# Two cross-attention layers and an MLP: a new order of work on every engine, other PSUM banks, one softmax tile moved to GpSimd

### What does this kernel compute?

```
# x: (2, 256, 256), xf: (2, 512, 256); 16 heads of 128, F = 1024, all f32
def block(x, xf, ln, wq, bq, wk, bk, wv, bv, wo, bo, bias_k, bias_v):
    h  = layer_norm(x, *ln)
    qh, kh, vh = heads(h @ wq + bq), heads(xf @ wk + bk), heads(xf @ wv + bv)
    kh, vh = concat([kh, bias_k]), concat([vh, bias_v])       # one learned key more
    w  = softmax(einsum('bqhk,bthk->bhqt', qh, kh) / sqrt(128))
    return x + einsum('bhqt,bthk->bqhk', w, vh).reshape(...) @ wo + bo
x = block(x, ctx, ...1)
x = block(x, ctx, ...2)
h = layer_norm(x, *ln_mlp)
return x + gelu(h @ w_fc1 + b_fc1) @ w_fc2 + b_fc2
```

### What does the change do?

The first step of a layer, the middle step and the last step each get a new list on every compute engine, and new bank tables; the first step becomes a function of its own. One tile in eight that ScalarE normalised is now normalised by GpSimd, and counted so. The standardised first half of the next layer norm is computed and transposed at the end of the last step, before both the second layer and the MLP (before, only ahead of the MLP). Instruction counts and shapes are otherwise the same. The core of the diff, with TensorE's and GpSimd's middle step in full, ScalarE's cut:

```diff
-S_BANKS = {"step": [0, 1, 3, 4, 1, 2, 5, 0], "last": [0, 1, 3, 4, 1, 2, 4, 5]}
+S_BANKS = {"first": [5, 4, 3, 2, 5, 0, 1, 3], "step": [0, 1, 3, 4, 1, 2, 5, 0], "last": [0, 1, 3, 4, 2, 3, 4, 5]}
...
+NORMS_ACT, NORMS_POOL = 3, 5
+ACT_TILES, POOL_TILES = [0, 1, 0, 3], [2, 3, 5, 0]
...
 # GpSimd, middle step
+            def step(pair, layer):
                 pool.wait_ge(k_filled, NK * (pair + 1))
                 split_wk(pair + 1)
                 pool.wait_ge(s_filled, NS * pair + 1)
                 split_wo(pair - 1)
-                normalise(pair, 0, [1])
-                moved_rest(pair - 1, layer, 2)
-                normalise(pair, 1, [1])
-                value_rest(pair, 0)
-                moved_rest(pair - 1, layer, 3)
-                value_rest(pair, 1)
-                normalise(pair, 2, [0, 1])
+                normalise(pair, 0, [0, 1])
+                normalise(pair, 1, [1])
+                moved_rest(pair - 1, layer, 2)
+                moved_rest(pair - 1, layer, 3)
+                value_rest(pair, 0)
+                normalise(pair, 2, [0])
+                value_rest(pair, 1)
+                normalise(pair, 2, [1])
                 next_wq(pair)
                 moved_rest(pair, layer, 0)
                 value_rest(pair, 2)
-                value_rest(pair, 3)
                 next_wv(pair)
+                value_rest(pair, 3)
...
 # ScalarE, head of the middle step
-                exponential(pair, 0, 0, "step", layer, first)
-                exponential(pair, 0, 1, "step", layer, first)
-                    round_o(pair - 1, 0, "step")
-                    round_moved(pair - 1, layer, 2)
+                round_moved(pair - 1, layer, 2)
+                exponential(pair, 0, 0, "step", layer)
+                round_o(pair - 1, 0, "step")
+                exponential(pair, 0, 1, "step", layer)
...
 # TensorE, middle step from scores(1, 1) on, its waits left out but two
-                    pe.wait_ge(wv_split, pair + 1)
-                    project_v(0, "step")
-                    context(1, "step")
-                    pe.wait_ge(wo_split, pair)
-                    unit_output(0)
-                scores(2, 0, "step")
-                scores(2, 1, "step")
-                    project_v(1, "step")
-                    unit_output(1)
-                project_q(0, "step")
-                scores(3, 0, "step")
-                scores(3, 1, "step")
-                    context(2, "step")
-                project_k(0, "step")
-                project_k(1, "step")
-                    context(3, "step")
-                    unit_output(2)
-                project_q(1, "step")
-                project_k(2, "step")
-                    project_v(2, "step")
-                    project_v(3, "step")
-                project_k(3, "step")
-                    unit_output(3)
+                pe.wait_ge(wv_split, pair + 1)
+                project_v(0, "step")
+                context(1, "step")
+                scores(2, 0, "step")
+                scores(2, 1, "step")
+                project_q(0, "step")
+                project_v(1, "step")
+                pe.wait_ge(wo_split, pair)
+                unit_output(0)
+                unit_output(1)
+                scores(3, 0, "step")
+                scores(3, 1, "step")
+                project_k(0, "step")
+                context(2, "step")
+                project_k(1, "step")
+                project_q(1, "step")
+                context(3, "step")
+                project_v(2, "step")
+                project_k(2, "step")
+                project_v(3, "step")
+                unit_output(2)
+                project_k(3, "step")
+                unit_output(3)
...
 # TensorE, end of the last step
-                if final:
-                    transpose_z(LAYERS, 0, "mlp")
-                pe.wait_ge(o_split, NU * nxt)
+                transpose_z(layer + 1, 0, "mlp" if final else "between")
+                pe.wait_ge(o_split, NU * (pair + 1))
                 unit_output(3, stop=True)
```

More of the change, by code:

```diff
@@ L44 @@
 RUN = CTB * QTB * BLK
-S_BANKS = {"step": [0, 1, 3, 4, 1, 2, 5, 0], "last": [0, 1, 3, 4, 1, 2, 4, 5]}
[L49 to L54, removed]
+S_BANKS = {"first": [5, 4, 3, 2, 5, 0, 1, 3], "step": [0, 1, 3, 4, 1, 2, 5, 0], "last": [0, 1, 3, 4, 2, 3, 4, 5]}
+C_BANKS = {"step": [2, 0, 2, 5], "last": [2, 1, 0, 2], "own": [4, 1, 3, 4]}
+V_BANKS = {"step": [5, 4, 0, 2], "last": [5, 0, 1, 3], "prologue": [1, 4, 3, 5], "between": [3, 2, 4, 5]}
+K_BANKS = {"first": [4, 5, 3, 4], "step": [1, 3, 1, 3], "last": [2, 2, 1, 5], "prologue": [0, 1, 2, 3]}
+Q_BANKS = {"first": [2, 1], "step": [3, 4], "prologue": [0, 2], "between": [0, 1]}
+PT_BANKS = [3, 1, 4, 0, 3, 0, 5, 0]
+H_BANKS = {"prologue": [0, 2], "between": [0, 1], "mlp": [0, 5]}
+NORMS_ACT, NORMS_POOL = 3, 5
+ACT_TILES, POOL_TILES = [0, 1, 0, 3], [2, 3, 5, 0]
 NG = BATCH * FT
@@ L424, in prologue @@
                     inverse_deviation(layer, 0)
+                    pool.wait_ge(k_filled, NK * (first + 1))
+                    split_wk(first + 1)
                     inverse_deviation(layer, 1)
[L426 removed]
                 for m in range(NV):
@@ L484, in _ @@
             prologue(0)
-            step(0, 0, first=True)
+            first_step(0, 0)
             with pool.Fori(1, PAIRS - 1) as pair:
@@ L493, in _ @@
             prologue(1)
-            step(PAIRS, 1, first=True)
+            first_step(PAIRS, 1)
             with pool.Fori(PAIRS + 1, ALL_PAIRS - 1) as pair:
@@ new lines, in prologue @@
+                first, where = PAIRS * layer, PROLOGUES[layer]
+                if layer == 0:
+                    round_v(first, 0)
+                    round_h(layer, 0)
+                    round_h(layer, 1)
+                    round_v(first, 1)
+                    round_q(first, 0, where)
+                    round_v(first, 2)
+                else:
+                    round_h(layer, 0)
+                    round_v(first, 0)
+                    round_v(first, 1)
+                    round_h(layer, 1)
+                    round_v(first, 2)
+                    round_q(first, 0, where)
@@ new lines, in prologue, with first_step @@
+                round_q(first, 1, where)
+                round_v(first, 3)
+            def first_step(pair, layer):
+                exponential(pair, 0, 0, "first", layer, first=True)
+                exponential(pair, 0, 1, "first", layer, first=True)
+                exponential(pair, 1, 0, "first", layer, first=True)
+                exponential(pair, 1, 1, "first", layer, first=True)
+                normalise(pair, 1, [0])
+                round_q(pair + 1, 0, "first")
+                exponential(pair, 2, 0, "first", layer, first=True)
+                exponential(pair, 2, 1, "first", layer, first=True)
+                round_k(pair + 1, 0, "first")
+                exponential(pair, 3, 0, "first", layer, first=True)
+                exponential(pair, 3, 1, "first", layer, first=True)
+                round_k(pair + 1, 1, "first")
+                round_q(pair + 1, 1, "first")
+                normalise(pair, 3, [0, 1])
+                round_k(pair + 1, 2, "first")
+                round_k(pair + 1, 3, "first")
+                round_moved(pair, layer, 0, first=True)
+                round_moved(pair, layer, 1, first=True)
@@ new lines, in step @@
+            def step(pair, layer):
+                round_moved(pair - 1, layer, 2)
+                exponential(pair, 0, 0, "step", layer)
+                round_o(pair - 1, 0, "step")
+                exponential(pair, 0, 1, "step", layer)
+                exponential(pair, 1, 0, "step", layer)
+                exponential(pair, 1, 1, "step", layer)
+                round_o(pair - 1, 1, "step")
+                round_v(pair, 0, layer)
+                round_moved(pair - 1, layer, 3)
+                normalise(pair, 1, [0])
+                exponential(pair, 2, 0, "step", layer)
+                round_q(pair + 1, 0, "step")
+                exponential(pair, 2, 1, "step", layer)
+                round_v(pair, 1, layer)
+                exponential(pair, 3, 0, "step", layer)
+                round_o(pair - 1, 2, "step")
+                exponential(pair, 3, 1, "step", layer)
@@ L617, in step @@
                 round_k(pair + 1, 0, "step")
                 round_k(pair + 1, 1, "step")
[L619 to L622, removed]
+                normalise(pair, 3, [0, 1])
                 round_q(pair + 1, 1, "step")
[L624 to L635, removed]
+                round_moved(pair, layer, 0)
@@ L637, in last_step @@
+                round_moved(pair, layer, 1)
+                round_o(pair - 1, 3, "step")
+                round_v(pair, 2, layer)
+                round_k(pair + 1, 2, "step")
+                round_k(pair + 1, 3, "step")
+                round_v(pair, 3, layer)
             def last_step(pair, layer, final=False):
                 exponential(pair, 0, 0, "last", layer)
```

(164 more changed lines are left out.)

328 lines of the change are left out of this document (122 added, 206 removed).

### What does the profiler show before the change?

The page is one execution under the profiler, slowest core; times in us unless marked ns, Lnnn a source line. Parts: engine busy times, 40 slices in busy tenths (PEclk is TensorE's granted clock), DMA queues, the critical chain, the costliest instruction groups (busy, mean ns, idle before and its releaser), DMA issues.

```text
span 551.1 us, 10923 instructions
## 1 busy us (share of the span) xinstructions
PE 502.6 (91%) x3217; PEld 445.7 (81%) x3217; DVE 427.3 (78%) x864; ACT 340.0 (62%) x715; POOL 400.4 (73%) x359
## 2 busy tenths in 40 slices
PE   8988999989898989999977898989999998989787
PEld 6867888979787878888865797878888897878687
DVE  3989697878787887766778787878878797865784
ACT  3466757676675766657266666756675757766432
POOL 4747878796969696985754969696978879695730
PEclk9988999999999999999989999999999999999999
DMA  7339665838476666620207685765766574810101
GB/s 262 115 114 251 187 193 168 231 115 248 113 245 155 193 188 171 192 58 21 90 25 240 175 253 135 227 161 178 198 179 180 179 221 133 242 26 1 40 0 40
DMA packets 54181, 84.66 MB, mean 154 GB/s; under 512 B 6010, under 2 KB 34830, under 8 KB 54158
## 3 DMA queue, kind: packets, MB, share of 16 engines
q1 hardware_dynamic: 54158, 84.38, 52.2%
HBM read 54.47 MB, written 29.88 MB: 153 GB/s over the span
## 4 chain that ended last, share of the span: by engine, by line
PE 51%; POOL 29%; issue 10%; DVE 7%; ACT 2%; POOLq 1%; ACTq 0%; DVEq 0%
PE ring L1032 34%; PE acc L1032 8%; POOL v_lo L380 8%; PE ps_ctx L1032 7%; POOL pT_lo L392 5%; POOL wq_lo L329 3%; POOL wo_lo L329 3%; POOL vbias L342 2%; POOL wq_hi L327 2%; POOL wo_hi L327 2%; POOL wk_hi L327 2%; DVE z_sb L817 2%; POOL wv_hi L327 2%; PE ring L1070 1%; DVE row_max L780 1%
## 5 line engine op out<-in xcount | busy, mean ns | idle before, releaser
L573 ACT ACTIVATE probs<-ring,shift 128x512 f32<-128x512 f32 x112 | 76.8, 686 | 74.2 <-DVE shift L785 74.2
L380 POOL TENSOR_TENSOR v_lo<-v_sum,v_hi 128x512 fp32r<-128x512 f32 x64 | 95.0, 1487 | 31.8 <-ACT v_hi L531 31.6
L780 DVE TENSOR_REDUCE row_max<-ring 128x1 f32<-128x512 f32 x112 | 74.8, 683 | 26.5 <-PE ring L1032 26.4
L752 DVE STREAM_TRANSPOSE blocks<-probs 128x512 f32<-128x512 f32 x112 | 72.0, 684 | 0.6
L1032 PE MATMUL ring<-pT_lo,v_hi 128*128 128x256 f32 x240 | 67.6, 282 | 1.5 <-DVE v_sum L737 0.9
L392 POOL TENSOR_TENSOR pT_lo<-wf_lo,pT_hi 128x1024 fp32r<-128x1024 f32 x28 | 67.5, 2411 | 0.0
L1032 PE MATMUL ring<-pT_hi,v_lo 128*128 128x256 f32 x240 | 67.4, 281 | 0.0
L1032 PE MATMUL ring<-pT_hi,v_hi 128*128 128x256 f32 x240 | 67.3, 280 | 0.0
L387 POOL TENSOR_SCALAR probs<-probs,inv 128x512 f32<-128x512 f32 x64 | 44.2, 698 | 25.9 <-DVE inv L792 25.9
L722 DVE SCALAR_TENSOR_TENSOR k_lo<-ring,cols,k_hi 128x512 fp32r<-128x512 f32 x60 | 44.6, 750 | 16.7 <-ACT k_hi L518 16.6
L518 ACT ACTIVATE k_hi<-ring,cols 128x512 fp32r<-128x512 f32 x60 | 41.1, 689 | 22.8 <-PE ring L1032 22.8
(11 more groups left out here) (171 smaller groups left out, 1617.2 us busy)
## 6 DMA issues: line engine op xcount, KB each, us to landing
spill<-blocks SPq DMA_DIRECT2D x56, 512.0 KB, 2.6
wf_hi<-spill SPq DMA_DIRECT2D x112, 128.0 KB, 3.4
wf_lo<-spill SPq DMA_DIRECT2D x112, 128.0 KB, 3.3
wk_raw<-wk_in SPq DMA_DIRECT2D x17, 256.0 KB, 2.8
wq_raw<-wq_in SPq DMA_DIRECT2D x17, 256.0 KB, 3.7
wv_raw<-wv_in SPq DMA_DIRECT2D x16, 256.0 KB, 2.8
vrows<-vrows_in SPq DMA_DIRECT2D x16, 256.0 KB, 3.4
wo_raw<-wo_in SPq DMA_DIRECT2D x16, 256.0 KB, 2.7
```

Source lines behind the costliest of these rows:

```text
L380: pool.tensor_tensor(v_lo[:, 2 * m:2 * m + 2, :], v_sum[:, m % 2, :].rearrange("p (t c) -> p t c", c=PW), v_hi[:, 2 * m:2 * m + 2, :].bitc ...
L573: act.activation(probs[:, u, q, :], ring[S_BANKS[where][QTB * u + q]][:], ACT.Exp, bias=shift[:, u, q:q + 1], scale=SCALE, accum_out=row_s ...
L752: last = dve.transpose(blocks[:, u % 2, :, :, q, :].rearrange("p g c b -> p c g b"), probs[:, u, q, :].rearrange("p (c g b) -> p c g b", g ...
L780: dve.reduce_max(row_max[:, u, q:q + 1], ring[S_BANKS[where][QTB * u + q]][:], AX_X).then_inc(max_done, 1)
```

### How long did it take before?

| | before |
|---|---|
| median of three runs | 554.42 us |
| profiled execution, own time | 552.94 us |
| its span | 551.1 us |
| mean granted TensorE clock | 0.991 |
| busy: TensorE matmul | 502.6 us (91%) |
| busy: VectorE | 427.3 us (78%) |
| busy: GpSimd | 400.4 us (73%) |
| busy: ScalarE | 340.0 us (62%) |

### Did it help?

Faster: a run takes 4.4% less time than it did.

| | before | after |
|---|---|---|
| median | 553.97 us (4 runs) | 529.33 us (4 runs, 528.79 to 530.64) |
| ratio to before, 95% interval | | 0.9562 (0.9543 to 0.9581) |
| profiled execution: own time, span | 552.94, 551.1 us | 530.64, 528.8 us |
| busy: TensorE, VectorE, GpSimd, ScalarE | 502.6, 427.3, 400.4, 340.0 us | 500.2, 424.1, 411.1, 327.8 us |
| mean granted TensorE clock | 0.991 | 0.980 |

The account below looks back on a forecast made before the run. TensorE was taken to bound the kernel, losing time in two waits a step on GpSimd's weight splits. 554.4 - 16 (middle steps) - 3 (layer boundary) = 535 us, range 527 to 546.

Parts of the forecast that it names:

- the middle steps: Twelve middle steps: 20 us from both waits, less about 4 us for new waits, leaving 16 us.
- the two waits: TensorE's waits on GpSimd's output and value weight splits, 0.95 and 0.71 us a step; nearly whole gone, 20 us.
- the moved tile: Tile moved to GpSimd: claimed to cost GpSimd little, since it has slack.
- The way to the slower side: ScalarE's unit 2 rounding lands late: 2.2 us lost against 1.66 saved a step, about 561 us; slower 0.06.
- new small waits: Reordered lists, with VectorE 80% busy, should give back about 4 us.
- the earlier query product: TensorE's last query product, on which GpSimd's list hangs, done earlier to help remove the waits; no size of its own.
- the layer boundary: Between the layers: beginning the layer norm in the last step should save about 3 us of TensorE's idle time.

### Why the time fell by 25 us, and where the prediction of 19 us was off

**The main cause.** In ten of the twelve middle steps TensorE waited twice for weights that GpSimd splits, 0.71 us for the value weights and 0.95 us for the output weights, and nothing else held it up; in the first middle step of each layer the wait on the output weights stood beside others. With only two lines moved on the kernel before, the first output product behind the second value product and the split of the value weights ahead of the last value rest, the time was 530.06 us, against 529.33 us for the whole change and 553.65 us for the kernel before beside it. That is 23.6 of the 24.6 us. In both kernels TensorE's matmuls then fill the middle steps from the second on wholly (139.0 of 139.0 us over five steps, and 139.1 of 139.1), and so the new banks, the tile moved to GpSimd and the other lists could win nothing more there.

**What was right.** The prediction named the two waits as what bounds the loop and said that both would go nearly whole. It held that GpSimd has room for the moved tile: over five middle steps its busy time rose from 121.0 to 124.3 us, in 139.1 us instead of 149.8, with no wait of TensorE on it. The way to the slower side that it named, ScalarE rounding the moved unit 2 first and so holding up the exponentials, did not come in ten of the twelve steps: there the rounding waits 2.3 us for TensorE to free its buffer, not for the data. In the first middle step of each layer it did come, in part: ScalarE stood 6.2 and 4.5 us for the unit to land, the exponentials behind it, and TensorE waited 0.7 us on the exponentials once. ScalarE's timeline, layer one:

```profile
51.81 1.06 ACT L558 ACTIVATE pT_hi<-wf_lo 128x1024 fp32r<-128x1024 f32 x1 [6.19 <-DMA wf_lo<-spill]
```

ScalarE's wait right ahead of the exponentials went from 74.2 to 4.5 us in all, as the page of each kernel shows in its group of exponentials; part of that idle time now stands ahead of the rounding. Before:

```profile
L573 ACT ACTIVATE probs<-ring,shift 128x512 f32<-128x512 f32 x112 | 76.8, 686 | 74.2 <-DVE shift L785 74.2
```

After:

```profile
L583 ACT ACTIVATE probs<-ring,shift 128x512 f32<-128x512 f32 x110 | 74.7, 681 | 4.5 <-DVE shift L812 4.2
```

With the two lines alone it is still 47.1 us, and TensorE has no idle time in the five middle steps, so that what is left of the large number cost TensorE nothing in the loop:

```profile
L574 ACT ACTIVATE probs<-ring,shift 128x512 f32<-128x512 f32 x112 | 76.8, 686 | 47.1 <-DVE shift L786 47.0
```

**The step that was mis-sized: the middle steps, 16 us forecast, 21.3 measured in ten of them and 24.0 in all twelve with the two lines alone.** It was the sum of two errors on one side. First, a wait was priced by its idle time, 0.95 and 0.71 us. A matmul is drawn 0.28 us long while the next one starts 0.12 us later, so 0.16 us of each hole is covered by the drawn end of the matmul before it (a matmul of 512 columns is drawn 0.39 us at a distance of 0.23, which is the same 0.16): the starts are 1.10 and 0.89 us further apart, 1.98 and not 1.66 us a step. The first matmul after each wait also holds the next one back, 0.19 and 0.22 us instead of 0.12, which is the other 0.16 us. With the wait on the output weights alone taken away a step fell by 1.21 us and with both by 2.14. Second, 4 us were taken off for new small waits in the reordered loop, and from the second middle step on there were none: five steps went from 149.8 to 139.1 us with TensorE never idle. The Trainium skill, page "Perfetto Trace Analysis", section "Identifying the Most-Contended Engine", says that the matmul's busy share is a poor measure since matmuls are pipelined, and points to the weight loads' busy share instead; the traces here agree: for the same work in five steps the drawn matmul time fell from 141.4 to 139.1 us, while the weight loads took 126.1 and 126.2 us, 84% of the time before and 91% after.

**The step that was right for a reason only half seen: two waits added up.** The prediction took each wait with a remedy of its own. They are links of one chain: from the last query product on GpSimd works through query weights, value rests, value weights, key weights and output weights with one pause of 0.18 us. With the value weights alone split earlier the time was 550.99 us, 2.7 us less, and not the 11 us that its waits promise: the sum of both waits stayed, 22.7 us against 22.5. Only the two remedies together make the sum hold. Nor was the earlier query product needed, which the prediction gave as part of the reason; it goes with a chain that starts 2 us earlier in the step, which is a second remedy. In the changed kernel, with it in place, putting the output product back cost 5.5 us in one run (a wait of 0.36 us a step), where moving that product alone on the kernel before had brought 12.6.

**The step that failed: the layer boundary, 3 us forecast, nothing gained.** The stretch from the last step of layer one to the second middle step of layer two went from 104.2 to 104.8 us. With the two lines alone, and the old boundary, it took 102.5 us; 1.2 of these 1.7 us less are its first middle step. The layer norm was begun earlier on VectorE and TensorE, but what it needs from GpSimd was not moved. VectorE stood 5.3 and 2.6 us at the ends of the two layers for the addition of the output bias to the residual, with the splits of the last own probabilities queued behind, and TensorE waited 3.3 and 3.4 us for its last context. Behind the first of these waits the granted clock was 0.50 for 6.8 us, which cost some 2.5 us more; in the changed kernel with only the output product put back, which has the same boundary and less time at that clock, the stretch took 103.5 us. With GpSimd's addition to the residual earlier the kernel took 524.81 us; with the inverse deviation ahead of the MLP weights besides, 521.18 us, so 8.1 us below the change. In this last kernel the stretch took 98.4 us, 5.8 less than in the kernel before the change. So the expected gain was there, and was given back as a new wait and the low clock behind it. The forecast of 535 us came within 6 us by some luck: it had 8 us too little for the middle steps and 3 us too much for the boundary, and these partly cancel. The head of the first middle step has another new wait, 1.9 us a layer on GpSimd's `pT_lo`; no run takes it away, and none shows what the new first step brings by itself.

### What carries over to other kernels?

Before two waits on one engine are added up, follow that engine's list: when it runs without a pause from one release to both, curing the first alone moves its time to the second, and the cheapest cure may be on the waiting side, to ask later. When work is begun earlier on one engine, list what it needs from each of the others, and look what stands behind it in its own in-order list; a hoisted instruction that waits holds back work that TensorE needs. A bottleneck engine's lost time is read from the distances of its starts, and a large wait on another engine says nothing before TensorE is seen to wait for it.

### What did the runs show of the hardware?

GpSimd and VectorE held each other up where both read from SBUF, and that was part of the chain. In each middle step of the kernel before, VectorE's 128x1024 split of the moved probabilities is issued while GpSimd is at a split of its own, and GpSimd's next one, a value rest, takes 2.29 us where the same instruction takes 1.29 us elsewhere (timelines, before):

```profile
133.51 2.41 POOL L392 TENSOR_TENSOR pT_lo<-wf_hi,pT_hi 128x1024 fp32r<-128x1024 f32 x1
135.88 2.29 POOL L380 TENSOR_TENSOR v_lo<-v_sum,v_hi 128x512 fp32r<-128x512 f32 x1
```

```profile
134.82 2.19 DVE L759 TENSOR_TENSOR pT_lo<-wf_hi,pT_hi 128x1024 fp32r<-128x1024 f32 x1
```

GpSimd's first ends at 135.92, VectorE's at 137.01, which is 1.09 later, and GpSimd's second at 138.17, which is 1.16 later and about its own length. In the kernel after, VectorE's split starts at 130.28 while a GpSimd instruction of 0.74 us runs until 130.62, and it ends at 131.71, again 1.09 later; the one caught behind it is now the rounding of the value weights, 1.59 us instead of 0.62:

```profile
130.28 1.43 DVE L786 TENSOR_TENSOR pT_lo<-wf_hi,pT_hi 128x1024 fp32r<-128x1024 f32 x1
```

```profile
129.88 0.74 POOL L347 TENSOR_TENSOR vbias<-vrows 128x256 f32<-128x256 f32 x1 [0.38 <-DVE v_sum L762]
130.60 1.59 POOL L332 TENSOR_SCALAR wv_hi<-wv_raw 128x512 fp32r<-128x512 f32 x1
```

So before the change each held the other up by about a microsecond a step, one waiting for the other's end; after it GpSimd still loses 1.0 us and VectorE 0.3. The Trainium skill, page "SBUF — State Buffer", section "Who interferes with whom", says that a VectorE instruction with two SBUF inputs contends with a GpSimd instruction that reads SBUF, and calls the lock on the ports that the two share exclusive; the traces agree. No run here took this clash away, so what it costs the kernel stays open.

The granted clock fell at the boundary: in the stretch with the layer boundary it was 0.95 in the kernel after and 0.98 before. TensorE had stood for 3.3 us, from 249.2 to 252.5, and this row begins shortly before it went on (busy time by stretch, columns as above: PE, PEld, DVE, ACT, POOL, clock, DMA share, GB/s):

```profile
251.90:258.70 6.80, 6.18 (x23) 5.60 (x24) 3.41 (x7) 1.70 (x3) 2.68 (x5) 0.50 0.22 77
```

0.50 is the level of 1.2 GHz, 1.00 that of 2.4 GHz. Matmuls of 512 columns start 0.43 instead of 0.23 us apart there, and a context with a key product behind it took 5.29 us, where they took 2.80 with both GpSimd pieces early. There the mean clock over the kernel was 0.993 instead of 0.980. So of the 6.4 us that the boundary stretch lost against that kernel in the profiled executions, 3.3 are TensorE's wait and about 2.5 the clock behind it; what the clock's share is at the end of layer two was not worked out.
